# Reading a PSUM tile straight into VectorE instead of through a ScalarE copy, in an eight-core Hawk/RWKV layer

## The chip, the cores and the metric

The kernel runs on all 8 NeuronCores of one Trainium2 chip. Each core takes one batch element (x is 8 x 4096 x 1024) with its own copy of all weights; the cores exchange nothing. The metric is the device time in microseconds of the slowest core.

## The reference

Both branches read the same layer-normalised input, and both are added to x:

```
xn = layernorm(x)                                   # over 1024 features
# Hawk branch, H = 1536
gate = xn @ Wg.T ;  u = xn @ Wi.T
y = causal depthwise conv(u, 4 taps) + conv_b
ig = sigmoid(y @ lru_Wi.T + bi) ;  rg = sigmoid(y @ lru_Wg.T + bg)
alpha = exp(-8 * softplus(lam) * rg)
beta  = sqrt(1 - alpha**2 + 1e-6)
h = scan over time: h = alpha * h + beta * ig * y
hawk = (gelu(gate) * h) @ Wo.T
# RWKV channel mix, D = 1024
xr, xk = token-shift mixes of xn
r = sigmoid(xr @ W_r.T) ;  k = relu(xk @ W_k.T)**2
ffn = r * (k @ W_v.T)
out = x + hawk + ffn
```

## The kernel before, in words

Features lie on the 128 partitions, time along the free dimension. The 4096 time steps go in 8 chunks of 512 (chunks 0 to 7 below), so D is 8 tiles of 128x512 and H is 12. Matmul operands are bf16, PSUM tiles are float32 and fill one of eight banks, `pb0` to `pb7`. Every matrix product is a call of `mm_group` (L290): 8 or 12 matmuls that add up in one bank.

The instruction order on each engine is the order of the calls of `P.op`; the helper derives the semaphore waits from the trackers in `reads=` and `writes=`. Every engine works through its own list in order, so a waiting instruction holds up all that is behind it.

A chunk goes through these stages:

- **B**: u (12 groups, copied from PSUM by ScalarE, L415), the convolution on VectorE (L421 to L430) giving `y_bf`, tanh for r (L440), gelu (L447, into `gg_bf`).
- **C1, units 0 to 5**: per unit two groups of 12 matmuls, each closed by a tanh on ScalarE (L463 `ti_hf`, L469 `trg_hf`).
- **E1 woven with C2, units 0 to 5**: E1 is the W_k group with relu and square on ScalarE (L512, L515). C2 is the gate and the recurrence of one unit.
- **A of the next chunk** (the function `mid`): layer norm and token shift.
- **C1, units 6 to 11**.
- **E2 woven with C2, units 6 to 11**: `e2(0), c2(6), e2(1), c2(7), ... e2(5), c2(11), e2(6), e2(7)`. The change is in this stage.
- **D**: eight groups of 12 matmuls over all twelve `gg_bf` tiles into banks 4 to 7, each followed by an add into x on VectorE (L564) and a store issued from ScalarE's queue (L569). Behind it stand the loads of x for the chunk after next (L583).

C2 of one unit is, in this order: on ScalarE alpha (exp, L476), its square (L479), ln (L482), exp (L485), the last three in one `beta2` buffer; on VectorE `igs` = (ti + 1) * beta (L489); then `xbh` = igs * y (L493), the scan (L497), the copy of its last column to `hc` (L501) and the product into `gg_bf` (L504). In chunk 0 the steps L493, L501 and L504 run on VectorE; in chunks 1 to 7 they run on GpSimd (POOL).

E2 of one unit is a W_v group of 8 matmuls into bank 2 or 3 in turn, a ScalarE copy of the bank to `diff2` (L523), on VectorE `scr` = (tf + 1) * diff2 (L527) and an add of it into x (L530). A bank can be filled again once it has been read.

Weights: in chunk 0 each block comes as float32 into one of three staging places, is cast on VectorE just ahead of its product (L269) and stored as bf16 in DRAM. Later chunks load the bf16 blocks from there into a ring of 9 slots (L280).

Of the kernel before, what the change touches and what calls it, by code (L numbers as in the profile page):

```python
# [5 lines left out]
F32 = mybir.dt.float32  # L6
BF16 = mybir.dt.bfloat16
F16 = mybir.dt.float16
AF = mybir.ActivationFunctionType
ALU = mybir.AluOpType  # L10
# [99 lines left out]
def build_program(S, T):  # L110
# [21 lines left out]
    def sb(name, shape, dt):  # L132
        return stack.enter_context(nc.sbuf_tensor(name, shape, dt))
# [11 lines left out]
    ka_bf = sb("ka_bf", [128, ND * T], BF16)  # L145
    alpha2 = sb("alpha2", [128, 3 * T], F32)
    xbh2 = sb("xbh2", [128, 2 * T], F32)
    beta2 = sb("beta2", [128, 2 * T], F32)
    igs2 = sb("igs2", [128, 3 * T], F32)
    scr2 = sb("scr2", [128, 2 * T], F32)  # L150
    diff2 = sb("diff2", [128, 2 * T], F32)
# [16 lines left out]
    psum = [stack.enter_context(nc.psum_tensor(f"pb{i}", [128, T], F32))  # L168
            for i in range(8)]
# [6 lines left out]
    P = Prog()  # L176
# [8 lines left out]
    t_ti = [Tr() for _ in range(NH)]  # L185
    t_trg = [Tr() for _ in range(NH)]
    t_tf = [Tr() for _ in range(ND)]
# [2 lines left out]
    t_ka = [Tr() for _ in range(ND)]  # L190
    t_alpha = [Tr() for _ in range(3)]
    t_xbh = [Tr() for _ in range(2)]
    t_beta = [Tr() for _ in range(2)]
    t_igs = [Tr() for _ in range(3)]
    t_s2 = [Tr() for _ in range(2)]
    t_diff = [Tr() for _ in range(2)]
# [12 lines left out]
    t_ps = [Tr(psum=True) for _ in range(8)]  # L209
    t_scr = {nm: [Tr() for _ in range(nb)] for nm, (nb, K) in W_GEOM.items()}  # L210

    def xv(cc, j):
        b = ((cc % 2) * ND + j) * T
        return x_sb[:, b:b + T]
# [9 lines left out]
    def tile(t_buf, j):  # L224
        return t_buf[:, j * T:(j + 1) * T]

    def rot(buf, i):
        return buf[:, (i % 2) * T:((i % 2) + 1) * T]
# [4 lines left out]
    def rot3(buf, i):  # L233
        return buf[:, (i % 3) * T:((i % 3) + 1) * T]
# [49 lines left out]
    def mm_group(ps_i, slot, K, rhs_views, rhs_trs, extra_reads=()):  # L284
        nk = K // 128
        rsv = ring_view(slot, K)
        for kh in range(nk):
# [10 lines left out]
         reads=[], writes=[t_cv], sem="cd0", inc=16)  # L298
    for j in range(ND):
        P.op("sync",  # L300
             lambda e, o=xv(0, j), ap=x_d.ap()[j * 128:(j + 1) * 128, 0:T]:
             e.dma_start(o, ap),
             reads=[], writes=[t_x[0][j]], sem=f"xd{j}", inc=16)
    P.op("vector", lambda e: e.memset(ones_bf[:], 1.0), writes=[t_ones])
    P.op("vector", lambda e: e.memset(ones_r[:], 1.0), writes=[t_onesr])
    t_cb = Tr()
# [8 lines left out]
         reads=[t_cv], writes=[t_sh])  # L315
    P.op("scalar", lambda e: e.activation(s_half[:], s_half[:], AF.Ln, bias=1.0),
         reads=[], writes=[t_sh])
    P.op("scalar", lambda e: e.activation(s_half[:], s_half[:], AF.Copy, scale=-4.0),
         reads=[], writes=[t_sh])
    P.op("scalar", lambda e: e.activation(bi_h[:], cv_sb[:, 72:84], AF.Copy, scale=0.5),  # L320
         reads=[t_cv], writes=[t_bih])
    P.op("scalar", lambda e: e.activation(bg_h[:], cv_sb[:, 84:96], AF.Copy, scale=0.5),
         reads=[t_cv], writes=[t_bgh])
# [130 lines left out]
    def plan_CE(c, mid=None):  # L454
        def plan_c1(j):
            P.scope = f"C1_{c}_{j}"
            pi = (4, 6, 2)[j % 3]
            pr = (5, 7, 3)[j % 3]
            s = fetch_weight("lwi", j, c)
            mm_group(pi, s, H, y_views, t_y)  # L460
            P.op("scalar", lambda e, o=tile(ti_hf, j), p=psum[pi],
                 b=bi_h[:, j:j + 1]:
                 e.activation(o, p[:, :], AF.Tanh, bias=b, scale=0.5),  # L463
                 reads=[t_ps[pi], t_bih], writes=[t_ti[j]])
            s = fetch_weight("lwg", j, c)
            mm_group(pr, s, H, y_views, t_y)
            P.op("scalar", lambda e, o=tile(trg_hf, j), p=psum[pr],
                 b=bg_h[:, j:j + 1]:
                 e.activation(o, p[:, :], AF.Tanh, bias=b, scale=0.5),  # L469
                 reads=[t_ps[pr], t_bgh], writes=[t_trg[j]])  # L470

        def plan_c2(j):
            P.scope = f"C2_{c}_{j}"
            sh = s_half[:, j:j + 1]
            P.op("scalar", lambda e, o=rot3(alpha2, j), i=tile(trg_hf, j),
                 sh=sh: e.activation(o, i, AF.Exp, bias=sh, scale=sh),  # L476
                 reads=[t_trg[j], t_sh], writes=[t_alpha[j % 3]])
            P.op("scalar", lambda e, o=rot(beta2, j), i=rot3(alpha2, j):
                 e.activation(o, i, AF.Square),  # L479
                 reads=[t_alpha[j % 3]], writes=[t_beta[j % 2]])  # L480
            P.op("scalar", lambda e, o=rot(beta2, j), i=rot(beta2, j):
                 e.activation(o, i, AF.Ln, bias=cb[:, 0:1], scale=-1.0),  # L482
                 reads=[t_cb], writes=[t_beta[j % 2]])
            P.op("scalar", lambda e, o=rot(beta2, j), i=rot(beta2, j):
                 e.activation(o, i, AF.Exp, bias=cb[:, 2:3], scale=0.5),  # L485
                 reads=[t_cb], writes=[t_beta[j % 2]])
            P.op("vector", lambda e, o=rot3(igs2, j), i=tile(ti_hf, j),
                 b=rot(beta2, j):
                 e.scalar_tensor_tensor(o, i, 1.0, b, ALU.add, ALU.mult),  # L489
                 reads=[t_ti[j], t_beta[j % 2]], writes=[t_igs[j % 3]])  # L490
            pe_ = "vector" if c == 0 else "gpsimd"
            P.op(pe_, lambda e, o=rot(xbh2, j), i=rot3(igs2, j),
                 y=tile(y_bf, j): e.tensor_mul(o, i, y),  # L493
                 reads=[t_igs[j % 3], t_y[j]], writes=[t_xbh[j % 2]])
            P.op("vector", lambda e, o=rot3(igs2, j), a=rot3(alpha2, j),
                 b=rot(xbh2, j), i=hc[:, j:j + 1]:
                 e.tensor_tensor_scan(o, a, b, i, ALU.mult, ALU.add),  # L497
                 reads=[t_alpha[j % 3], t_xbh[j % 2], t_hc],
                 writes=[t_igs[j % 3]])
            P.op(pe_, lambda e, o=hc[:, j:j + 1],  # L500
                 i=rot3(igs2, j)[:, T - 1:T]: e.tensor_copy(o, i),  # L501
                 reads=[t_igs[j % 3]], writes=[t_hc])
            P.op(pe_, lambda e, o=tile(gg_bf, j), h=rot3(igs2, j):
                 e.tensor_mul(o, o, h),  # L504
                 reads=[t_igs[j % 3]], writes=[t_gg[j]])

        def plan_e1(j):
            P.scope = f"E1_{c}_{j}"
            s = fetch_weight("wk", j, c)
            mm_group(0 + j % 2, s, D, xk_views, t_xk)  # L510
            P.op("scalar", lambda e, o=rot(scr2, j), p=psum[0 + j % 2]:
                 e.activation(o, p[:, :], AF.Relu),  # L512
                 reads=[t_ps[0 + j % 2]], writes=[t_s2[j % 2]])
            P.op("scalar", lambda e, o=tile(ka_bf, j), i=rot(scr2, j):
                 e.activation(o, i, AF.Square, scale=0.7071067811865476),  # L515
                 reads=[t_s2[j % 2]], writes=[t_ka[j]])

        def plan_e2(j):
            P.scope = f"E2_{c}_{j}"
            s = fetch_weight("wv", j, c)  # L520
            mm_group(2 + j % 2, s, D, ka_views, t_ka)
            P.op("scalar", lambda e, o=rot(diff2, j), p=psum[2 + j % 2]:
                 e.activation(o, p[:, :], AF.Copy),  # L523
                 reads=[t_ps[2 + j % 2]], writes=[t_diff[j % 2]])
            P.op("vector", lambda e, o=rot(scr2, j), i=tile(tf_hf, j),
                 v=rot(diff2, j):
                 e.scalar_tensor_tensor(o, i, 1.0, v, ALU.add, ALU.mult),  # L527
                 reads=[t_tf[j], t_diff[j % 2]], writes=[t_s2[j % 2]])
            P.op("vector", lambda e, o=xv(c, j), i=rot(scr2, j):
                 e.tensor_add(o, o, i),  # L530
                 reads=[t_s2[j % 2]], writes=[t_x[c % 2][j]])

        def weave(aa, bb):
            out = []
            na, nb = len(aa), len(bb)
            i = k = 0
            while i < na or k < nb:
                if i < na:
                    out.append(aa[i]); i += 1
                if k < nb:  # L540
                    out.append(bb[k]); k += 1
            return out

        for j in range(6):
            plan_c1(j)
        for unit in weave([(plan_e1, j) for j in range(ND)],
                          [(plan_c2, j) for j in range(6)]):
            unit[0](unit[1])
        if mid is not None:
            mid()  # L550
        for j in range(6, NH):
            plan_c1(j)
        for unit in weave([(plan_e2, j) for j in range(ND)],
                          [(plan_c2, j) for j in range(6, NH)]):
            unit[0](unit[1])
# [20 lines left out]
    for c in range(NCH):  # L576
        if c + 1 < NCH:
            for j in range(ND):
                P.op("scalar",
                     lambda e, o=xv(c + 1, j),  # L580
# [3 lines left out]
                     reads=[], writes=[t_x[(c + 1) % 2][j]],  # L584
# [3 lines left out]
        def mid():  # L588
            for j in range(3):
                plan_casts(c + 1, j)  # L590
            plan_A(c + 1)
# [63 lines left out]
```

How the kernel before makes its waits and increments, by code:

```python
                def body(e):  # L98
                    for waits, fn, s, inc in entries:
                        for ws, wv in waits:
                            e.wait_ge(sems[ws], wv)
                        if fn is not None:
                            ins = fn(e)
                            ins.then_inc(sems[s], inc)
```

## Time and profile before

| | us |
|---|---|
| median of 3 runs | 2092.14 (2091.38 to 2094.92) |
| the profiled execution, its own time | 2092.86 |
| span in that execution, slowest core (core 5) | 2091.2 |
| spans of the eight cores | 2080.1 to 2091.2 |
| busy: PE / VectorE / ScalarE / POOL | 1520.6 / 941.9 / 765.6 / 357.5 |
| PE idle before matmuls on `ka_bf` (E2) | 116.0 |
| PE idle before matmuls on `gg_bf` (D) | 101.7 |

The idle figures say how long TensorE stood before instructions of a group. PE busy is a modelled length: two matmuls in flight overlap in it. All cores run the same program within 0.6%, at a mean granted TensorE clock of 0.870 to 0.877 of full speed. In the stages the clock takes two levels, 1.2 GHz and 2.4 GHz (0.50 and 1.00 in the view of stretches).

### The profile page before, as it was taken

Reading aid. Unit: us, or ns where it says so; the run is one execution under the profiler, and the core shown is the slowest. Engines: PE = TensorE matmul, PEld = TensorE weight load, DVE = VectorE, ACT = ScalarE, POOL = GpSimd, SP = SyncE. Lnnn points to the kernel's source line nnn. Section 1 sums busy time; section 2 is a strip of 40 time slices with the busy share of each in tenths; the row PEclk is TensorE's granted clock in tenths of the full one; section 3 lists DMA queues with packets and bytes.
Section 4 is the critical chain, followed back from the end, with each engine's and each line's share of the span. In section 5 each row is a group of like instructions: output and inputs, shape, how many; then the busy total and the mean of one; then the engine's idle time right before and its main releaser. Section 6 shows DMA issues by size and latency. Waiting matters only on the chain.

```text
span 2091.2 us, 22929 instructions; the slowest of 8 cores (2080.1 to 2091.2 us)
## 1 busy us (share of the span) xinstructions
PE 1520.6 (73%) x6304; PEld 628.3 (30%) x6304; DVE 941.9 (45%) x1256; ACT 765.6 (37%) x1174; POOL 357.5 (17%) x524
## 2 busy tenths in 40 slices
PE   1457334437969699769968697859967897869886
PEld 0122111113423243224423243324423342324332
DVE  7542235344325560655236451656056532656125
ACT  2111331221364334541375135442375136423452
POOL 0121001001031200330032111230042103120122
PEclk7779667769988899889989899889989898989998
DMA  4569324538533364226523464236523553335442
GB/s 112 181 191 315 127 76 153 161 104 282 171 98 93 101 200 141 74 86 196 162 78 117 133 191 116 67 98 196 153 80 108 172 166 99 95 114 165 128 116 71
DMA packets 117260, 286.79 MB, mean 137 GB/s; under 512 B 13712, under 2 KB 13712, under 8 KB 117136
## 3 DMA queue, kind: packets, MB, share of 16 engines
q1 hardware_dynamic: 93456, 228.69, 37.6%
q10 hardware_dynamic: 17280, 31.46, 4.5%
q0 software_dynamic: 6400, 25.17, 2.9%
q8 instruction: 55, 0.90, 0.2%
q14 instruction: 69, 0.57, 0.1%
HBM read 243.33 MB, written 41.94 MB: 136 GB/s over the span
## 4 chain that ended last, share of the span: by engine, by line
PE 53%; DVE 12%; issue 11%; ACT 10%; DMA 7%; POOL 4%; ACTq 2%; DVEq 0%; POOLq 0%; SPq 0%
PE pb L290 50%; POOL xbh L493 3%; DVE igs L497 2%; DVE igs L489 2%; DVE ring L269 2%; DMA ring<-lwi 2%; ACT alpha L476 2%; ACT beta L482 2%; ACT beta L479 1%; ACTq L583 1%; DVE scr L527 1%; DMA wi_s<-ring 1%; PE pb L349 1%; DMA wr_s<-ring 1%; PE pb L353 1%
## 5 line engine op out<-in xcount | busy, mean ns | idle before, releaser
L290 PE MATMUL pb<-y_bf,ring 128*128 128x512 bf16 x2304 | 516.5, 386 | 45.2 <-DVE ring L269 45.2
L290 PE MATMUL pb<-xn_bf,ring 128*128 128x512 bf16 x1536 | 343.5, 381 | 59.0 <-DVE ring L269 44.9
L290 PEld LDWEIGHTS pb<-y_bf,ring 128*128 128x128 bf16 x2304 | 226.9, 99 | 338.6 <-issue 81.0
L489 DVE SCALAR_TENSOR_TENSOR igs<-ti_hf,beta 128x512 f32<-128x512 f16 x96 | 73.8, 769 | 457.4 <-ACT beta L485 457.3
L290 PE MATMUL pb<-gg_bf,ring 128*128 128x512 bf16 x768 | 193.2, 412 | 101.7 <-POOL gg_bf L504 85.6
L290 PE MATMUL pb<-xk_bf,ring 128*128 128x512 bf16 x512 | 151.3, 454 | 127.6 <-ACT scr L512 70.9
L290 PE MATMUL pb<-ka_bf,ring 128*128 128x512 bf16 x512 | 143.2, 435 | 116.0 <-ACT diff L523 60.1
L290 PEld LDWEIGHTS pb<-xn_bf,ring 128*128 128x128 bf16 x1536 | 149.1, 98 | 251.4 <-issue 73.8
L415 ACT ACTIVATE u_bf<-pb 128x512 bf16<-128x512 f32 x96 | 55.5, 600 | 375.3 <-PE pb L290 218.5
L497 DVE TENSOR_TENSOR_SCAN igs<-alpha,hc,xbh 128x512 f32<-128x512 f32 x96 | 123.3, 1284 | 147.6 <-POOL xbh L493 146.3
L493 POOL TENSOR_TENSOR xbh<-igs,y_bf 128x512 f32<-128x512 f32 x84 | 96.9, 1153 | 542.1 <-DVE igs L489 542.1
L426 DVE SCALAR_TENSOR_TENSOR scr<-u_bf,cv_sb,scr 128x512 f32<-128x512 bf16 x192 | 144.3, 751 | 20.5 <-DVE scr L421 0.5
L290 PE MATMUL pb<-xr_bf,ring 128*128 128x512 bf16 x512 | 116.3, 385 | 43.0 <-DVE ring L269 39.4
L290 PEld LDWEIGHTS pb<-gg_bf,ring 128*128 128x128 bf16 x768 | 79.6, 104 | 214.9 <-issue 140.8
L469 ACT ACTIVATE trg_hf<-pb,bg_h 128x512 f16<-128x512 f32 x96 | 66.0, 687 | 182.2 <-PE pb L290 182.2
L463 ACT ACTIVATE ti_hf<-pb,bi_h 128x512 f16<-128x512 f32 x96 | 66.0, 687 | 179.2 <-PE pb L290 179.1
L290 PEld LDWEIGHTS pb<-xk_bf,ring 128*128 128x128 bf16 x512 | 53.0, 109 | 223.0 <-issue 185.6
L269 DVE CAST ring<-ring 128x1024 bf16<-128x1024 f32 (+1 forms) x80 | 63.2, 797 | 124.0 <-PE pb L290 77.9
L290 PEld LDWEIGHTS pb<-ka_bf,ring 128*128 128x128 bf16 x512 | 51.6, 106 | 205.6 <-issue 165.6
L433 POOL COPY u_bf<-u_bf 128x3 bf16<-128x3 bf16 x96 | 34.8, 363 | 446.0 <-DVE y_bf L430 422.2
L564 DVE TENSOR_TENSOR x_sb<-x_sb,pb 128x512 f32<-128x512 f32 x64 | 44.0, 687 | 128.2 <-PE pb L290 128.2
L447 ACT ACTIVATE gg_bf<-pb 128x512 bf16<-128x512 f32 x96 | 57.3, 597 | 119.7 <-PE pb L290 112.8
(73 smaller groups left out, 1449.0 us busy)
## 6 DMA issues: line engine op xcount, KB each, us to landing
ring<-lwi_s SPq DMA_DIRECT2D x84, 384.0 KB, 3.3
ring<-lwg_s SPq DMA_DIRECT2D x84, 384.0 KB, 3.4
ring<-wi_s SPq DMA_DIRECT2D x84, 256.0 KB, 3.0
ring<-wg_s SPq DMA_DIRECT2D x84, 256.0 KB, 2.6
ring<-wo_s SPq DMA_DIRECT2D x56, 384.0 KB, 3.3
out<-x_sb ACTq DMA_DIRECT2D x64, 256.0 KB, 2.7
x_sb<-x ACTq DMA_DIRECT2D x56, 256.0 KB, 9.1
ring<-wr_s SPq DMA_DIRECT2D x56, 256.0 KB, 3.3
```

The source lines that it names most:

```text
L269: P.op("vector", lambda e, o=rsv, i=stage: e.tensor_copy(o, i), reads=[t_ring[2 * q], t_ring[2 * q + 1]], writes=[t_ring[s]])
L290: return e.matmul(p[:, :], rsv[:, kh * 128:(kh + 1) * 128], v, start=st, stop=sp)
L415: e.activation(o, p[:, :], AF.Copy),
L426: e.scalar_tensor_tensor(o, i, w, s2, ALU.mult, ALU.add),
L447: e.activation(o, p[:, :], AF.Gelu),
L463: e.activation(o, p[:, :], AF.Tanh, bias=b, scale=0.5),
L469: e.activation(o, p[:, :], AF.Tanh, bias=b, scale=0.5),
L476: sh=sh: e.activation(o, i, AF.Exp, bias=sh, scale=sh),
L489: e.scalar_tensor_tensor(o, i, 1.0, b, ALU.add, ALU.mult),
L493: y=tile(y_bf, j): e.tensor_mul(o, i, y),
L497: e.tensor_tensor_scan(o, a, b, i, ALU.mult, ALU.add),
L564: e.tensor_add(o, o, p[:, :]),
```

## The change

The E2 stage no longer copies the PSUM tile to SBUF on ScalarE: the VectorE multiply reads the bank itself. So one ScalarE instruction goes for each of the 64 E2 units, and the bank is released by VectorE instead of ScalarE. Apart from that `beta2` gets a third buffer.

```
-    beta2 = sb("beta2", [128, 2 * T], F32)
+    beta2 = sb("beta2", [128, 3 * T], F32)
...
-    t_beta = [Tr() for _ in range(2)]
+    t_beta = [Tr() for _ in range(3)]
...
-            P.op("scalar", lambda e, o=rot(beta2, j), i=rot3(alpha2, j):
+            P.op("scalar", lambda e, o=rot3(beta2, j), i=rot3(alpha2, j):
                  e.activation(o, i, AF.Square),
-                 reads=[t_alpha[j % 3]], writes=[t_beta[j % 2]])
+                 reads=[t_alpha[j % 3]], writes=[t_beta[j % 3]])
...
             mm_group(2 + j % 2, s, D, ka_views, t_ka)
-            P.op("scalar", lambda e, o=rot(diff2, j), p=psum[2 + j % 2]:
-                 e.activation(o, p[:, :], AF.Copy),
-                 reads=[t_ps[2 + j % 2]], writes=[t_diff[j % 2]])
             P.op("vector", lambda e, o=rot(scr2, j), i=tile(tf_hf, j),
-                 v=rot(diff2, j):
-                 e.scalar_tensor_tensor(o, i, 1.0, v, ALU.add, ALU.mult),
-                 reads=[t_tf[j], t_diff[j % 2]], writes=[t_s2[j % 2]])
+                 p=psum[2 + j % 2]:
+                 e.scalar_tensor_tensor(o, i, 1.0, p[:, :], ALU.add,
+                                        ALU.mult),
+                 reads=[t_tf[j], t_ps[2 + j % 2]], writes=[t_s2[j % 2]])
```

The other uses of `beta2` (L482, L485, L489) change from two to three buffers in the same way.

ScalarE in the E2 stage of chunk 0: first the order before (the last tanh of C1, then the copy of e2(0), the four steps of c2(6), the copy of e2(1)).

```order
L469 ACTIVATE trg_hf<-pb,bg_h 128x512 [waits sem_tensor]
L523 ACTIVATE diff<-pb 128x512 [waits sem_tensor,sem_vector]
L476 ACTIVATE alpha<-trg_hf,s_half 128x512 [waits sem_scalar]
L479 ACTIVATE beta<-alpha 128x512 [waits sem_scalar]
L482 ACTIVATE beta<-beta,cb 128x512 [waits sem_scalar]
L485 ACTIVATE beta<-beta,cb 128x512 [waits sem_scalar]
L523 ACTIVATE diff<-pb 128x512 [waits sem_tensor,sem_vector]
```

The same place after the change:

```order
L463 ACTIVATE ti_hf<-pb,bi_h 128x512 [waits sem_tensor]
L469 ACTIVATE trg_hf<-pb,bg_h 128x512 [waits sem_tensor]
L476 ACTIVATE alpha<-trg_hf,s_half 128x512 [waits sem_scalar]
L479 ACTIVATE beta<-alpha 128x512 [waits sem_scalar]
```

No instruction of ScalarE in this stage waits for TensorE any more once the last tanh is done.

VectorE in the E2 stage of the chunks 1 to 7, before (`scr` is the multiply, `x_sb` the add, the first `igs` is L489, the second the scan):

```order
L405 SCALAR_TENSOR_TENSOR xk_bf<-diff,cv_sb,xn_bf 128x512
L527 SCALAR_TENSOR_TENSOR scr<-tf_hf,diff 128x512 [waits sem_scalar]
L530 TENSOR_TENSOR x_sb<-x_sb,scr 128x512 [waits sem_vector]
L489 SCALAR_TENSOR_TENSOR igs<-ti_hf,beta 128x512 [waits sem_scalar]
L497 SCALAR_TENSOR_TENSOR igs<-alpha,hc,xbh 128x512 [waits sem_gpsimd,sem_vector]
L527 SCALAR_TENSOR_TENSOR scr<-tf_hf,diff 128x512 [waits sem_scalar]
```

And after:

```order
L405 SCALAR_TENSOR_TENSOR xk_bf<-diff,cv_sb,xn_bf 128x512
L524 SCALAR_TENSOR_TENSOR scr<-tf_hf,pb 128x512 [waits sem_tensor]
L528 TENSOR_TENSOR x_sb<-x_sb,scr 128x512 [waits sem_vector]
L489 SCALAR_TENSOR_TENSOR igs<-ti_hf,beta 128x512 [waits sem_scalar]
L497 SCALAR_TENSOR_TENSOR igs<-alpha,hc,xbh 128x512 [waits sem_gpsimd,sem_vector]
L524 SCALAR_TENSOR_TENSOR scr<-tf_hf,pb 128x512 [waits sem_tensor]
```

VectorE keeps its order. The multiply has another source, another line number (L524; the add is L528) and waits for TensorE instead of ScalarE.

## Rows read from the trace of the kernel before

**Rows 1.** The chain that ended last, whole execution: start us, us, what.

```profile
528.44 64.28 PE pb L290 x296
...
939.76 21.22 PE pb L290 x85
...
2067.32 20.65 PE pb L290 x85
```

**Rows 2.** Timeline, entry of E2 in chunk 2: start us, us, engine, instruction, idle before.

```profile
899.39 0.69 ACT L469 ACTIVATE trg_hf<-pb,bg_h 128x512 f16<-128x512 f32 x1 [1.90 <-PE pb L290]
...
901.67 0.80 ACT L476 ACTIVATE alpha<-trg_hf,s_half 128x512 f32<-128x512 f16 x1
...
906.21 0.69 DVE L489 SCALAR_TENSOR_TENSOR igs<-ti_hf,beta 128x512 f32<-128x512 f16 x1 [2.84 <-ACT beta L485]
```

**Rows 3.** Timeline, one turn of VectorE and POOL in that stage.

```profile
925.31 1.28 DVE L497 TENSOR_TENSOR_SCAN igs<-alpha,hc,xbh 128x512 f32<-128x512 f32 x1 [1.48 <-POOL xbh L493]
...
926.51 0.67 DVE L527 SCALAR_TENSOR_TENSOR scr<-tf_hf,diff 128x512 f32<-128x512 f16 x1
926.73 0.49 POOL L501 COPY hc<-igs 128x1 f32<-128x1 f32 x1 [1.59 <-DVE igs L497]
927.18 1.15 POOL L504 TENSOR_TENSOR gg_bf<-gg_bf,igs 128x512 bf16<-128x512 bf16 x1
...
927.28 1.60 DVE L530 TENSOR_TENSOR x_sb<-x_sb,scr 128x512 f32<-128x512 f32 x1
...
928.81 0.68 DVE L489 SCALAR_TENSOR_TENSOR igs<-ti_hf,beta 128x512 f32<-128x512 f16 x1
```

**Rows 4.** Timeline, POOL and VectorE elsewhere in chunk 2.

```profile
832.67 0.18 POOL L501 COPY hc<-igs 128x1 f32<-128x1 f32 x1 [1.59 <-DVE igs L497]
832.80 1.16 POOL L504 TENSOR_TENSOR gg_bf<-gg_bf,igs 128x512 bf16<-128x512 bf16 x1
...
868.78 1.27 POOL L393 TENSOR_TENSOR xn_bf<-diff,rb_sb 128x512 bf16<-128x512 f32 x1 [11.76 <-DVE diff L384]
869.34 0.69 DVE L388 TENSOR_TENSOR xn_bf<-diff,pb 128x512 bf16<-128x512 f32 x1
```

**Rows 5.** Timeline, TensorE's last E2 group and start of D, chunk 2.

```profile
922.47 1.89 PE L290 MATMUL pb<-ka_bf,ring 128*128 128x512 bf16 x8 [3.04 <-ACT diff L523]
...
924.19 2.10 PE L290 MATMUL pb<-gg_bf,ring 128*128 128x512 bf16 x9
...
938.46 1.15 POOL L504 TENSOR_TENSOR gg_bf<-gg_bf,igs 128x512 bf16<-128x512 bf16 x1
```

**Rows 6.** Stretches of 2 us: PE, PEld, DVE, ACT, POOL busy, PEclk, DMA, GB/s.

```profile
943.00:945.00 2.00, 2.00 (x6) 0.76 (x5) 0.00 (x0) 0.00 (x0) 0.00 (x0) 0.50 0.35 131
945.00:947.00 2.00, 2.00 (x11) 0.80 (x9) 0.69 (x1) 0.00 (x0) 0.00 (x0) 0.93 0.20 28
```

**Rows 7.** Timeline, E2 of chunk 0.

```profile
379.01 0.69 ACT L469 ACTIVATE trg_hf<-pb,bg_h 128x512 f16<-128x512 f32 x1 [2.64 <-PE pb L290]
...
381.70 0.80 ACT L476 ACTIVATE alpha<-trg_hf,s_half 128x512 f32<-128x512 f16 x1
...
406.46 0.60 ACT L523 ACTIVATE diff<-pb 128x512 f32<-128x512 f32 x1 [8.08 <-PE pb L290]
...
410.26 0.69 DVE L489 SCALAR_TENSOR_TENSOR igs<-ti_hf,beta 128x512 f32<-128x512 f16 x1 [1.61 <-ACT beta L485]
...
414.75 3.57 PE L290 MATMUL pb<-ka_bf,ring 128*128 128x512 bf16 x8 [8.44 <-DVE ring L269]
...
461.51 0.69 DVE L527 SCALAR_TENSOR_TENSOR scr<-tf_hf,diff 128x512 f32<-128x512 f16 x1 [4.56 <-ACT diff L523]
...
462.92 0.95 DVE L269 CAST ring<-ring 128x1536 bf16<-128x1536 f32 x1
```

**Rows 8.** DMA issues: queue, count, KB each, median us to landing.

```profile
ring<-wv SPq DMA_DIRECT2D x8, 512.0 KB, 5.4
```

**Rows 9.** Who waited for whom: us in total, times, longest.

```profile
ACT beta L479 <- DVE igs L489: 8.8, 13, 1.0
```

More of the change, by code:

```diff
@@ L477, in plan_c2 @@
                  reads=[t_trg[j], t_sh], writes=[t_alpha[j % 3]])
-            P.op("scalar", lambda e, o=rot(beta2, j), i=rot3(alpha2, j):
+            P.op("scalar", lambda e, o=rot3(beta2, j), i=rot3(alpha2, j):
                  e.activation(o, i, AF.Square),
-                 reads=[t_alpha[j % 3]], writes=[t_beta[j % 2]])
-            P.op("scalar", lambda e, o=rot(beta2, j), i=rot(beta2, j):
+                 reads=[t_alpha[j % 3]], writes=[t_beta[j % 3]])
+            P.op("scalar", lambda e, o=rot3(beta2, j), i=rot3(beta2, j):
                  e.activation(o, i, AF.Ln, bias=cb[:, 0:1], scale=-1.0),
-                 reads=[t_cb], writes=[t_beta[j % 2]])
-            P.op("scalar", lambda e, o=rot(beta2, j), i=rot(beta2, j):
+                 reads=[t_cb], writes=[t_beta[j % 3]])
+            P.op("scalar", lambda e, o=rot3(beta2, j), i=rot3(beta2, j):
                  e.activation(o, i, AF.Exp, bias=cb[:, 2:3], scale=0.5),
-                 reads=[t_cb], writes=[t_beta[j % 2]])
+                 reads=[t_cb], writes=[t_beta[j % 3]])
             P.op("vector", lambda e, o=rot3(igs2, j), i=tile(ti_hf, j),
-                 b=rot(beta2, j):
+                 b=rot3(beta2, j):
                  e.scalar_tensor_tensor(o, i, 1.0, b, ALU.add, ALU.mult),
-                 reads=[t_ti[j], t_beta[j % 2]], writes=[t_igs[j % 3]])
+                 reads=[t_ti[j], t_beta[j % 3]], writes=[t_igs[j % 3]])
             pe_ = "vector" if c == 0 else "gpsimd"
```

## The prediction, written before the changed kernel had run

> **What bounds the kernel now.** I read the chain of waits first. In every chunk it follows TensorE through B and C1, leaves it for the E2 stage, and comes back at the start of D: the row of 85 matmuls at 939.76 is D without its first eleven, and there is one such row in each of the chunks 1 to 7 [rows 1]. So what delays the start of that row delays the chunk, and the next chunk has nothing else to wait for. The timeline then shows what is done before it. The chain enters E2 through ScalarE: the last tanh of C1, the copy of e2(0), then the four steps of c2(6), on which the first `igs` (L489) waits [rows 2]. From there it runs in a circle between VectorE and POOL: `igs`, `xbh`, scan, then the multiply and the add of E2, then the next `igs` [rows 3]. The `igs` at 906.21 and the one at 928.81 are four turns apart, (928.81 - 906.21) / 4 = 5.65 us a turn [rows 2, 3]. ScalarE is ahead of this circle and TensorE too: its last E2 group started at 922.47, and the first nine matmuls of D were done soon after 924.19, while the last `gg_bf` was written at 938.46 + 1.15 [rows 5]. TensorE stands while VectorE and POOL finish.
>
> Chunk 0 is another case. There the cast of the next weight block stands on VectorE behind each c2, so each turn is one serial path: cast, 8 matmuls, copy, then on ScalarE the four steps of c2 behind the copy, then VectorE [rows 7].
>
> **The change, part by part.**
>
> *Entry of E2, chunks 1 to 7.* The copy goes, so alpha of c2(6) can follow the tanh, which ended at 899.39 + 0.69 = 900.08; it started at 901.67 [rows 2]. ScalarE's steps behind it keep their lengths, so the first `igs` comes 1.6 us earlier. That is shorter than the 2.84 us VectorE idled for it, and the multiply of e2(0) needs only its own group, which is done by then.
>
> *The turn, chunks 1 to 7.* The copy was not in the circle, so taking it away shortens no turn by itself. What may shorten it is the source of the multiply. POOL's copy of one column to `hc` took 0.49 us in this stage, where it ran beside the multiply, and 0.18 us elsewhere, where VectorE stood [rows 3, 4]; it ends with the multiply, as if POOL could not read while VectorE reads two SBUF tiles. The add then takes 1.60 us because it starts beside `gg_bf` on POOL and gets through only when that is done [rows 3]. The other way round, L388 has one source in PSUM; it started at 869.34 in the middle of a POOL product (868.78 to 870.05), and neither was longer than its usual [rows 4]. The new multiply has one source in PSUM, like L388. So I take `hc` at 0.18, `gg_bf` 0.31 us earlier, and the add and the next `igs` 0.31 us earlier. Bounds: 0 (the multiply is another instruction than L388) to 0.31 us a turn; I take 0.31, from the nearest row. The turns between scan(6) and scan(11) are five, and the last `hc` ahead of gg(11) is a sixth: 6 x 0.31 = 1.9 us.
>
> The Trainium skill, "SBUF — State Buffer", Who interferes with whom, says the same of the mechanism: a VectorE instruction with at most one SBUF input, outside the two-port modes, does not contend with GpSimd. By that rule, which the L388 row agrees with, the term is 1.9 us a chunk; a lock held whatever the source would make it 0.
>
> *Length of the multiply.* L527 took 0.67 us from SBUF; L388, with a source in PSUM, 0.69, while TensorE was writing other banks [rows 3, 4]. I cost it at nothing; 0.02 us in some 50 multiplies on the path is 1 us, kept in the range. Against the change speaks the Trainium skill, "VectorE: DVE Perf Modes", The TRN2 errata: its table gives VectorE 58 cycles and the elements from SBUF, 120 and the elements from PSUM. An estimate from that page: 62 cycles at 0.96 GHz, 0.065 us for each multiply on the path, some 3.3 us in all. The trace shows a third of it, and the measurement decides.
>
> *The start of D.* gg(11) ends 1.6 + 1.9 = 3.5 us earlier, so the row of 85 could start at 939.76 - 3.5 = 936.3. But TensorE is no longer far ahead: a bank of E2 is now released by the multiply, in the circle. Group 7 needs the multiply of e2(5), which was at 926.51 + 5.65 = 932.16 and comes 1.6 + 4 x 0.31 = 2.8 earlier; with its 0.7 group 7 starts at 930.1, not 922.47. Behind it stand the eleven matmuls of D that do not need gg(11): 19 in one piece. At full clock one takes 64.28 / 296 = 0.217 us [rows 1]. At the low level, 8 took 3.57 against 1.89 [rows 5, 7]: 0.21 us more for each, 0.427. The clock has been low at such restarts: D's first matmuls ran at 0.50 until about 945.3 [rows 6]. How long it stays low I read from the rows of 85: at full clock they would take 18.45 us, they took 20.65 (lowest) to 21.22 (highest), so 2.2 to 2.8 us lost, and at half speed that is 4.4 to 5.5 us of low clock after a restart. Counted from 930.1, 10 to 13 matmuls go at 0.427, the rest at 0.217: the piece ends at 936.4 to 936.9. So the row of 85 starts at about 936.6, 3.15 us earlier, nearly together with gg(11).
>
> And it starts on a clock that is already up: the low stretch now lies over the group and the eleven, beside work of VectorE and POOL. D gets the 2.2 to 2.8 us back, 2.5 on average. Per chunk 3.15 + 2.5 = 5.65, times 7: 39.6 us.
>
> *Chunk 0.* The entry gains as above: alpha at 379.01 + 0.69 = 379.70 instead of 381.70, 2.0 us [rows 7]. In the five turns behind it, from the end of a group to `igs` took 410.26 - 406.46 = 3.80 us, through the copy and ScalarE's four steps. Now those steps wait for no group and are done before; what is left is multiply and add, 462.92 - 461.51 = 1.41 us. That is 2.39 us a turn, 12.0 in five. The last two units, e2(6) and e2(7), lose the copy alone: 0.60 and a hand-over, together 1.3 us. Sum 15.3 us. It needs the weight block in time: a load lands 5.4 us after its issue [rows 8], three are ahead, and a turn is still over 9 us.
>
> *Third beta buffer.* ScalarE waited 8.8 us in all for a free one [rows 9], always ahead of the circle. Without the copy it is further ahead. Worth nothing.
>
> *Sum.* 39.6 + 15.3 = 54.9 us. The profiled execution took 2092.9 with a span of 2091.2; it stands 0.7 above the median. 2092.9 - 54.9 = 2038.0, and on the footing of the median **2037 us**.
>
> **The rivals.**
>
> *No gain on the shared port.* The multiply still holds POOL up. Then gg(11) ends 1.6 us earlier and TensorE is ready before; 1.6 + 2.5 = 4.1 a chunk, 28.7 + 15.3 = 44.0: 2048 us. For it: the row that speaks is of another instruction. Chance 0.12.
>
> *The clock gives nothing back.* The clock stays low through group 7 and the eleven and through as much of D as now. The 19 end at 930.1 + 19 x 0.427 = 938.2: 1.6 us a chunk, 11.2 + 15.3 = 26.5: 2066 us. For it: in the circle TensorE works 8 matmuls a turn, as thin a load as it ever has. Against it: every restart in the rows of 85 was over within 5.5 us. Chance 0.12.
>
> *Chunk 0 keeps its pace*, because something else there (a staging load, the cast) was as late: only the entry and the last two copies, 3.3 us instead of 15.3: 2049 us. Against it: casts wait for nothing but their place in VectorE's list. Chance 0.04.
>
> *More than forecast*: the clock is up already in group 7 and D starts with gg(11): 3.5 + 2.8 = 6.3 a chunk, 44.1, and 16 in chunk 0: 2032 us. Chance 0.07.
>
> *Slower: the bank is held too long.* Place: group 7 and the head of D, which now stand behind VectorE's circle. Price: each us that the clock stays low costs half a us. With the 19 ending at 938.2, D would end at 938.2 + 18.45 + half of the low time t in it; before it ended at 939.76 + 21.22 = 960.98. Even there t must pass 8.7 us, and 13 us with chunk 0's 15.3 us shared over seven chunks, to make the kernel slower. If D ran low throughout, 85 x 0.427 = 36.3 us, a chunk would cost 13.5 us more: 2092 + 94 - 15 = 2171 us. Against it: 5.5 us was the longest read. Chance 0.03.
>
> *No change*: something between the parts gives all of it back. Chance 0.02.
>
> **How the numbers follow.** The forecast has 0.60; its own range is 2031 to 2044 (entry 1.5 to 1.7 us, clock 2.2 to 2.8, start of D 2.9 to 3.5, the PSUM read up to 1). Adding the two rivals at 2048 and 2049, and "more", gives 0.83; some of the clock rival lies between 2048 and 2066. Range 2027 to 2058. About 4 us (0.2%) is what a measurement can tell from no change. Faster 0.95, same 0.02, slower 0.03.
>
> **What would show it.** `hc` at 0.18 and a turn of 5.3 us in E2; the first `igs` of E2 5.2 us after the start of the last tanh, where it was 906.21 - 899.39 = 6.8; the last E2 group running straight into D; rows of 85 in 18.5 us; turns of about 9.5 us in chunk 0 where they were 12; ScalarE never waiting for TensorE in E2. I am wrong if the multiply is over 0.7 us, if `hc` stays at 0.49, or if D starts with the clock at 0.50.

## The result and the profile after

| | before | after |
|---|---|---|
| median | 2092.14 us (2089.86 to 2094.92, 7 runs) | 2032.00 us (2028.28 to 2041.59, 8 runs) |
| ratio of the two | | 0.9716, 95% interval 0.9697 to 0.9734 |
| spans of the eight cores | 2080.1 to 2091.2 | 2013.7 to 2029.8 |
| the profiled execution, its own time | 2092.86 | 2031.32 |

The medians here and below leave out executions in which the cores of a die showed a lower granted clock (one of eight of the kernel before, 2289 us).

The change made the kernel 2.8% faster, some 60 us; 2037 was forecast. To see where they are I took from the timelines of all eight cores, in each chunk, the start of the last tanh of C1 and of the first and the last add of D. Means over the cores:

| us | before | after | difference | forecast |
|---|---|---|---|---|
| chunk 0, start to last tanh | 376.2 | 377.8 | +1.6 | 0 |
| chunk 0, last tanh to first add of D | 89.9 | 73.5 | -16.4 | -15.3 |
| chunk 0, D | 31.9 | 31.9 | 0 | 0 |
| chunks 1 to 7, last tanh to first add of D | 294.6 | 270.2 | -24.4 | -22.0 |
| chunks 1 to 7, D, first to last add | 135.9 | 118.9 | -17.0 | -17.5 |
| chunks 1 to 7, all the rest | 1153.5 | 1147.0 | -6.5 | 0 |

The differences add up to 62.7 us, by which the mean span of the cores fell; the span of the slowest core fell by 61.4.

The timeline of the changed kernel's slowest core (core 0), E2 of chunk 2, beside [rows 2, 3]. Columns: start us, us, engine, instruction, idle before.

```profile
880.24 0.69 ACT L469 ACTIVATE trg_hf<-pb,bg_h 128x512 f16<-128x512 f32 x1 [1.90 <-PE pb L290]
...
880.82 0.80 ACT L476 ACTIVATE alpha<-trg_hf,s_half 128x512 f32<-128x512 f16 x1
...
885.36 0.69 DVE L489 SCALAR_TENSOR_TENSOR igs<-ti_hf,beta 128x512 f32<-128x512 f16 x1 [1.90 <-ACT beta L485]
...
904.93 0.66 DVE L524 SCALAR_TENSOR_TENSOR scr<-tf_hf,pb 128x512 f32<-128x512 f16 x1
905.14 0.18 POOL L501 COPY hc<-igs 128x1 f32<-128x1 f32 x1 [1.59 <-DVE igs L497]
...
905.84 3.47 PE L290 MATMUL pb<-ka_bf,ring 128*128 128x512 bf16 x8 [3.65 <-DVE scr L524]
906.91 0.68 DVE L489 SCALAR_TENSOR_TENSOR igs<-ti_hf,beta 128x512 f32<-128x512 f16 x1
...
911.33 2.46 PE L290 MATMUL pb<-ka_bf,ring 128*128 128x512 bf16 x8 [2.01 <-DVE scr L524]
912.24 0.68 DVE L489 SCALAR_TENSOR_TENSOR igs<-ti_hf,beta 128x512 f32<-128x512 f16 x1
...
913.58 22.18 PE L290 MATMUL pb<-gg_bf,ring 128*128 128x512 bf16 x94
...
915.94 1.16 POOL L504 TENSOR_TENSOR gg_bf<-gg_bf,igs 128x512 bf16<-128x512 bf16 x1
```

Alpha follows the tanh at once; from that tanh to the first `igs` is 5.12 us, where it was 6.82. The copy of one column takes 0.18 us beside the multiply, where it took 0.49; the multiply itself, from PSUM, 0.66. Two `igs` are 912.24 - 906.91 = 5.33 us apart, where it was 5.65. And the last E2 group (911.33) runs into D (913.58) without a break: D is one row of 94 recorded matmuls of its 96, and the last `gg_bf` tile, done at 915.94 + 1.16 = 917.10, falls inside it. From there to the row's end at 935.76 it is 18.66 us, 0.15 of it a hand-over as before the change (939.76 - 939.61): 18.5 us for the last 85 matmuls, where it was 21.22. Stretches of this piece (columns as in [rows 6]):

```profile
909.00:911.00 2.00, 0.32 (x1) 0.00 (x0) 1.86 (x2) 0.00 (x0) 0.53 (x2) 0.98 0.22 48
911.00:913.00 2.00, 1.67 (x7) 0.76 (x8) 1.90 (x2) 0.00 (x0) 0.77 (x1) 0.87 0.45 157
913.00:915.00 2.00, 2.00 (x6) 0.75 (x5) 0.61 (x1) 0.00 (x0) 1.15 (x1) 0.50 0.01 4
915.00:917.00 2.00, 2.00 (x9) 0.71 (x7) 1.90 (x3) 0.00 (x0) 1.19 (x2) 0.77 0.35 127
917.00:919.00 2.00, 1.95 (x10) 0.90 (x10) 1.90 (x4) 0.00 (x0) 0.11 (x1) 1.00 0.20 14
```

The clock (PEclk) is up when the last E2 group starts, falls within that group, is up again before 917 and stays up: 1.00 from 917 to 919, where the first stretch of [rows 6] has 0.50. In D it is up in every chunk of every core: in the 56 cases (8 cores, 7 chunks) TensorE ran at 1.2 GHz for 5.0 us of D on average before the change, and for none after it.

E2 of chunk 0 in the same trace, beside [rows 7]:

```profile
402.66 3.57 PE L290 MATMUL pb<-ka_bf,ring 128*128 128x512 bf16 x8 [5.98 <-DVE ring L269]
...
406.34 0.69 DVE L524 SCALAR_TENSOR_TENSOR scr<-tf_hf,pb 128x512 f32<-128x512 f16 x1 [3.83 <-PE pb L290]
...
407.74 0.68 DVE L489 SCALAR_TENSOR_TENSOR igs<-ti_hf,beta 128x512 f32<-128x512 f16 x1
...
412.21 3.57 PE L290 MATMUL pb<-ka_bf,ring 128*128 128x512 bf16 x8 [5.98 <-DVE ring L269]
...
447.10 1.67 PE L290 MATMUL pb<-ka_bf,ring 128*128 128x512 bf16 x7 [2.55 <-DVE ring L269]
```

A turn is 9.55 us, and `igs` starts 1.40 us after the multiply instead of 3.80 us after the copy: ScalarE's steps are done before. The last row, the group of e2(7), is a fast one: it took 1.67 us, where 3.57 us was the rule. The row of 7 is a group of 8 with one record missing.

### The profile page after: what moved, and what is told of

Its sections match the earlier page's. It is cut to its first block, busy times and chain, and to the rows that moved or that the text cites. A ratio compares the mean times of both kernels' runs of the same rounds, so it can differ in the third digit from the quotient of the medians.

```text
span 2029.8 us, 22546 instructions; the slowest of 8 cores (2013.7 to 2029.8 us)
## 1 busy us (share of the span) xinstructions
PE 1515.2 (75%) x6179; PEld 629.5 (31%) x6304; DVE 928.3 (46%) x1256; ACT 731.2 (36%) x1110; POOL 345.0 (17%) x524
## 4 chain that ended last, share of the span: by engine, by line
PE 54%; DVE 12%; issue 11%; ACT 9%; DMA 7%; POOL 4%; ACTq 2%; DVEq 0%; POOLq 0%; SPq 0%
PE pb L290 51%; POOL xbh L493 4%; DVE igs L497 2%; DVE igs L489 2%; DVE ring L269 2%; ACT alpha L476 1%; DVE scr L524 1%; ACTq L581 1%; ACT beta L482 1%; ACT beta L479 1%; DMA wi_s<-ring 1%; PE pb L349 1%; DMA lwi_s<-ring 1%; DMA wr_s<-ring 1%; DMA ring<-lwi 1%
## 5 line engine op out<-in xcount | busy, mean ns | idle before, releaser
L290 PE MATMUL pb<-xn_bf,ring 128*128 128x512 bf16 x1509 | 342.1, 381 | 57.8 <-DVE ring L269 44.8
L489 DVE SCALAR_TENSOR_TENSOR igs<-ti_hf,beta 128x512 f32<-128x512 f16 x96 | 73.6, 766 | 443.5 <-ACT beta L485 443.4
L290 PE MATMUL pb<-ka_bf,ring 128*128 128x512 bf16 x501 | 164.9, 490 | 137.6 <-DVE scr L524 96.2
L290 PE MATMUL pb<-gg_bf,ring 128*128 128x512 bf16 x752 | 176.0, 391 | 17.4 <-DVE ring L269 15.3
L290 PEld LDWEIGHTS pb<-ka_bf,ring 128*128 128x128 bf16 x512 | 56.1, 115 | 242.7 <-issue 212.5
L504 POOL TENSOR_TENSOR gg_bf<-gg_bf,igs 128x512 bf16<-128x512 bf16 x84 | 99.0, 1179 | 0.4 <-issue 0.4
```

What stands on the lines that cost most here:

```text
L290: return e.matmul(p[:, :], rsv[:, kh * 128:(kh + 1) * 128], v, start=st, stop=sp)
```

## The experiments

All are compared with the kernel before on the same chip; its median there was 2094.5 to 2097.3 us, so the ratio is the better measure. "Rest" is the last line of the table above. The code cuts are not whole; `...` stands for what is left out.

**1. The third beta buffer alone.**

```
-    beta2 = sb("beta2", [128, 2 * T], F32)      # in the kernel before
+    beta2 = sb("beta2", [128, 3 * T], F32)
...
```

> The kernel before with the third beta buffer alone; the ScalarE copy stays. My theory: ScalarE's waits for a free beta buffer were 8.8 us in all and lay ahead of the circle of VectorE and POOL, so nothing changes: within 3 us of the kernel before, about 2092 us. Rival: the buffer carries a part of the gain, in the first C2 half (woven with E1, where ScalarE sets the pace), and explains the 6 us that the changed kernel gained outside E2 and D: then 2085 to 2088 us.

The other uses of `beta2` change with it. Measured: 2094.1 us, ratio 1.0008 (0.9973 to 1.0042). E2 of the chunks 1 to 7 took 294.6 us, as before, the rest 1153.3. The buffer is worth nothing, and it is not the 6.5 us.

**2. The PSUM source alone.**

```
-    beta2 = sb("beta2", [128, 3 * T], F32)      # in the changed kernel
+    beta2 = sb("beta2", [128, 2 * T], F32)
...
```

> The changed kernel with two beta buffers again, so the PSUM source alone. My theory: the whole gain is here, about 2032 us, ratio 0.971, as in the full change. Rival: without the copy ScalarE runs further ahead and now needs the third buffer; in chunk 0, where a turn is 9.6 us, two would still do, but if not, the first igs of a turn waits and the time is 2038 us or more.

Measured: 2031.7 us, ratio 0.9691 (0.9652 to 0.9730). The stages are those of the changed kernel: 73.4 in chunk 0, 270.3 and 118.8 in the others. All of the gain comes with the edit of E2, the copy gone and the multiply reading the bank.

**3. Chunk 0 alone.**

```
+            if c == 0:     # multiply reads the bank, no copy
...
+            else:          # copy and multiply as before
...
```

> The kernel before with the PSUM source in chunk 0 only; the chunks 1 to 7 keep copy and SBUF source. My theory: only chunk 0's E2 gets shorter, from 89.9 to about 73.5 us, so 2092.5 - 16.4 = 2076 us. Rival: chunk 0's shortening is partly eaten by the weight loads and stores behind it (D of chunk 0, the first load of bf16 weights), then 2080 to 2088 us.

Measured: 2077.6 us, ratio 0.9918 (0.9897 to 0.9938), 17 us less. Chunk 0's E2 took 73.7 us, every other stage what it took before, but for 2 us more ahead of it. So the term adds up by itself and nothing behind it takes it back.

**4. The copy put back, unread.** It separates ScalarE's order from the multiply's source.

```
+            P.op("scalar", lambda e, o=rot(diff2, j), p=psum[2 + j % 2]:
+                 e.activation(o, p[:, :], AF.Copy),
+                 reads=[t_ps[2 + j % 2]], writes=[t_diff[j % 2]])
```

> The changed kernel with the ScalarE copy put back, its result unread: the multiply still reads PSUM. ScalarE's order is that of before. My theory: what depended on ScalarE's order is lost: 16 us in chunk 0 and 1.6 us at the entry of E2 in each of seven chunks (11 us), while hc at 0.18 us, the turn of 5.33 us and the start of D on a full clock stay: 2032 + 27 = 2059 us. Rival: the gain came from fewer instructions on ScalarE and nothing from the source; then it is at the time of before, 2092 us.

Measured: 2064.8 us, ratio 0.9846 (0.9797 to 0.9894). Chunk 0's E2 was back at 89.3 us, the others' at 282.6 (12.4 above the changed kernel, 1.8 a chunk), D at 121.3. The timeline of E2, chunk 2, core 5:

```profile
890.72 0.60 ACT L523 ACTIVATE diff<-pb 128x512 f32<-128x512 f32 x1 [1.09 <-PE pb L290]
891.21 0.80 ACT L476 ACTIVATE alpha<-trg_hf,s_half 128x512 f32<-128x512 f16 x1
...
895.75 0.69 DVE L489 SCALAR_TENSOR_TENSOR igs<-ti_hf,beta 128x512 f32<-128x512 f16 x1 [2.78 <-ACT beta L485]
...
899.11 0.66 DVE L527 SCALAR_TENSOR_TENSOR scr<-tf_hf,pb 128x512 f32<-128x512 f16 x1
899.33 0.18 POOL L501 COPY hc<-igs 128x1 f32<-128x1 f32 x1 [1.59 <-DVE igs L497]
```

Alpha waits behind the copy again, and the first `igs` with it: 6.85 us behind the start of the last tanh on average, as before the change. But `hc` stays at 0.18 us. Expected 2059; the 6 us above it are the 2.4 us of D, 1.2 us in E2 and the rest. The 2.4 us are not the clock in D, which was up in all 56 cases. In 23 of them TensorE was late: of the eleven matmuls ahead of the last `gg_bf` tile it had run six to eight when that tile was done, and D took 17.8 us from the first to the last add there, 16.97 elsewhere. The rival (all by fewer instructions on ScalarE) would be at 2092 and is refuted.

**5. The same waits, another source.** The multiply waits for the W_v group and releases its bank as in the changed kernel, but reads an SBUF tile that is there already; W_v's product is left out of the result.

```
-                 p=psum[2 + j % 2]:
-                 e.scalar_tensor_tensor(o, i, 1.0, p[:, :], ALU.add,
+                 p=rot(diff2, j):
+                 e.scalar_tensor_tensor(o, i, 1.0, p, ALU.add,
...
```

> The changed kernel with the multiply reading an SBUF tile that is already there instead of the bank; it still waits for the W_v group and releases the bank as in the changed kernel. It leaves W_v's product out of the result. No copy on ScalarE. My theory (two SBUF sources hold POOL's one-column copy up): hc back at 0.49 us, the turn back at 5.65 us, so 1.5 to 1.9 us more in each of seven chunks and nothing in chunk 0, where POOL does none of it: 2032 + 12 = 2044 us. Rival: the turn got shorter because ScalarE's copies were gone; then the turn stays at 5.33 us and the time at 2032 us.

Measured: 2043.6 us (3 runs, 2040.9 to 2050.7), ratio 0.9745 (0.9698 to 0.9793). Its timeline of chunk 2, core 5:

```profile
886.51 0.67 DVE L524 SCALAR_TENSOR_TENSOR scr<-tf_hf,diff 128x512 f32<-128x512 f16 x1
886.73 0.49 POOL L501 COPY hc<-igs 128x1 f32<-128x1 f32 x1 [1.59 <-DVE igs L497]
...
888.81 0.68 DVE L489 SCALAR_TENSOR_TENSOR igs<-ti_hf,beta 128x512 f32<-128x512 f16 x1
...
894.46 0.68 DVE L489 SCALAR_TENSOR_TENSOR igs<-ti_hf,beta 128x512 f32<-128x512 f16 x1
```

0.49 us and a turn of 5.65 us are back, with no copy on ScalarE. E2 took 282.7 us, 12.5 or 1.8 a chunk above the changed kernel (forecast for this term: 1.9); chunk 0 73.8 and D 118.8, as in it. This is the cleanest of the runs: of ScalarE's copies there are none in either, and only where the operand lies differs. The Trainium skill, "SBUF — State Buffer", Who interferes with whom, has it that a VectorE instruction with at most one SBUF input, outside the two-port modes, does not contend with GpSimd. This case's traces agree: `hc` took 0.18 us beside the PSUM multiply and 0.49 us beside the SBUF one.

**6. Four banks for E2.** TensorE may run ahead again.

```
-            mm_group(2 + j % 2, s, D, ka_views, t_ka)
+            pv = (2, 3, 0, 1)[j % 4]
+            mm_group(pv, s, D, ka_views, t_ka)
...
```

> The changed kernel with four PSUM banks for E2 (2, 3, 0, 1 in turn) instead of two. TensorE can run four groups ahead of the multiplies again, so its last E2 group and the head of D no longer run straight into D. My theory (D gained 2.4 us a chunk because the low-clock restart moved in front of the last gg tile): gg(11) still comes as early, but TensorE has stood before D, D takes 19.4 us again instead of 17.0, and the kernel is slower than the changed one by about 7 x 2.2 = 15 us: 2047 us. Rival: D got shorter for another reason (adds or stores better placed), or TensorE stays at full clock: then 2032 us or less.

Measured: 2054.8 us, ratio 0.9796 (0.9759 to 0.9833). TensorE and POOL in chunk 2, core 5:

```profile
903.79 2.10 PE L290 MATMUL pb<-gg_bf,ring 128*128 128x512 bf16 x9
908.36 0.38 PE L290 MATMUL pb<-gg_bf,ring 128*128 128x512 bf16 x1 [2.47 <-POOL gg_bf L504]
913.69 0.59 PE L290 MATMUL pb<-gg_bf,ring 128*128 128x512 bf16 x1 [4.95 <-POOL gg_bf L504]
919.02 21.07 PE L290 MATMUL pb<-gg_bf,ring 128*128 128x512 bf16 x85 [4.75 <-POOL gg_bf L504]
```

E2 took 270.2 us, exactly as in the changed kernel, but D 136.4 instead of 118.9: 2.5 us a chunk. TensorE had its work done early, stood, and took 21.07 us for the 85 matmuls, as in [rows 1]; on average 5.1 us of D were at the low clock. More buffers made the kernel slower, since they moved idle time to just ahead of the work that counts. The last 8 us above the expected 2047 are in the rest (1156.3 us), most of them between the end of D and the first tanh of B (181.7 us instead of 173.5); I can't name their cause.

**7. `xbh` on VectorE in all chunks.** A try to shorten the turn further.

```
-            P.op(pe_, lambda e, o=rot(xbh2, j), i=rot3(igs2, j),
+            P.op("vector", lambda e, o=rot(xbh2, j), i=rot3(igs2, j),
...
```

> The changed kernel with xbh = igs * y on VectorE in all chunks; hc and the gg product stay on POOL. By the rows igs to scan takes 2.15 us through POOL and took 1.6 us on VectorE in chunk 0, so a turn should fall from 5.33 to about 4.8 us, 2.7 to 3.2 us in each of seven chunks, and about 1.5 us more where the first C2 half ends: 25 to 30 us in all, 2003 to 2007 us. Rival: VectorE then reaches its own limit or the product on POOL is held up by the extra two-source instruction: no gain, 2032 us.

Measured: 2007.2 us, ratio 0.9555 (0.9508 to 0.9602). A turn in chunk 2, core 5:

```profile
898.04 0.68 DVE L489 SCALAR_TENSOR_TENSOR igs<-ti_hf,beta 128x512 f32<-128x512 f16 x1
...
902.81 0.68 DVE L489 SCALAR_TENSOR_TENSOR igs<-ti_hf,beta 128x512 f32<-128x512 f16 x1
```

4.77 us a turn; E2 took 246.2 us, 3.4 a chunk less than in the changed kernel. From the first relu of E1 to the first tanh of C1 behind A the seven chunks took 318.1 us instead of 326.1.

**8. E1's square as a product with the bank, on VectorE** (on top of 7).

```
-            P.op("scalar", lambda e, o=tile(ka_bf, j), i=rot(scr2, j):
-                 e.activation(o, i, AF.Square, scale=0.7071067811865476),
+            P.op("vector", lambda e, o=tile(ka_bf, j), i=rot(scr2, j),
+                 p=psum[0 + j % 2]:
+                 e.scalar_tensor_tensor(o, i, 0.5, p[:, :], ALU.mult,
+                                        ALU.mult),
...
```

> On top of the version with xbh on VectorE: the same idea in E1. ScalarE keeps the relu into SBUF, its square goes, and VectorE multiplies the relu (SBUF) by the bank itself (PSUM), times 0.5. In the first C2 half ScalarE sets the pace, 4.3 us a turn of which the square is 0.63. My theory: a turn falls to about 3.65 us, some 4 us in each of seven chunks, and 4 us in chunk 0: 2007 - 32 = 1975 us. Rival: VectorE, with four instructions a turn and POOL's product between them, becomes the bound at 4.3 us: 2007 us.

Measured: 2000.7 us, ratio 0.9545 (0.9509 to 0.9580), not told apart from 7. The expectation (1975) failed. The first C2 half, chunk 2, core 5:

```profile
809.57 1.16 POOL L504 TENSOR_TENSOR gg_bf<-gg_bf,igs 128x512 bf16<-128x512 bf16 x1
...
809.80 1.48 DVE L489 SCALAR_TENSOR_TENSOR igs<-ti_hf,beta 128x512 f32<-128x512 f16 x1
...
813.96 1.48 DVE L489 SCALAR_TENSOR_TENSOR igs<-ti_hf,beta 128x512 f32<-128x512 f16 x1
```

A turn is 4.16 us, not 3.65: `igs` has two SBUF sources and takes 1.48 us instead of 0.68 when it starts beside POOL's product. With it VectorE's four instructions fill the turn (1.48 + 0.69 + 1.28 + 0.66 = 4.11 us), which is the rival: ScalarE was relieved and VectorE became the bound. From the first relu of E1 to the first tanh of C1 behind A it took 318.2 us in all, against 318.1 in 7.

**9. The product into `gg_bf` on VectorE too** (on top of 7).

```
-            P.op(pe_, lambda e, o=tile(gg_bf, j), h=rot3(igs2, j):
+            P.op("vector", lambda e, o=tile(gg_bf, j), h=rot3(igs2, j):
...
```

> On top of the version with xbh on VectorE: the product into gg_bf on VectorE as well; POOL keeps the one-column copy. It tells whether hand-overs to POOL or the work itself make the turn. My theory: the turn is now VectorE's own work, and 5.06 us by chunk 0's rows (0.80 + 0.80 + 1.39 + 0.07 + 0.60 + 0.80 + 0.60) against 4.77 us, since the product no longer runs beside the PSUM multiply: about 2 us a chunk slower, 2020 us. Rival: hand-overs were the cost, then it is faster than 2007 us.

Measured: 2016.4 us (3 runs, 2011.5 to 2020.4), ratio 0.9614 (0.9574 to 0.9654); E2 256.4 us, 1.5 a chunk more than in 7, with a turn of 5.0 us as expected. In this stage POOL is worth using for the product, which runs beside the PSUM multiply; `xbh`, which VectorE has to wait for, is better on VectorE.

**10. The loads of x from SP's queue.**

```
-                P.op("scalar",
+                P.op("sync",
                      lambda e, o=xv(c + 1, j),
...
```

> The changed kernel with the loads of x issued from SP's queue instead of ScalarE's. It asks where the 6 us come from that the change gained outside E2 and D: 2 of them lie between the end of D and the first copy of u, where ScalarE first issues eight loads (4.6 to 7.2 us) while four filled banks wait for it. My theory: that stretch falls from about 7 us to the 1.7 us of the last chunk, which has no loads, in six chunks: 2032 - 32 = 2000 us. Rival: the stretch is set by the DMA rings or by TensorE, or SP's loads of weights come late behind the loads of x: 2025 us or more.

Measured: 2090.6 us, ratio 0.9973 (0.9951 to 0.9996): the whole gain gone, in the rest (1207.1 us), between the end of D and the first tanh of B (236.7 us instead of 173.5). The expectation (2000) failed. I had not seen that these loads overwrite tiles whose stores are on their way. Who waited for whom in SP's queue (us in total, times, longest), here:

```profile
SPq L101 <- DMA out<-x_sb: 178.4, 49, 13.6
```

and in the changed kernel:

```profile
SPq L101 <- DMA out<-x_sb: 30.3, 8, 13.6
```

Those 8 are the waits for the last stores at the program's end. Up to 2060 us the view has

```profile
SPq L101 <- DMA out<-x_sb: 148.1, 41, 12.8
```

for this run, and no such line for the changed kernel up to 2010 us. SP works through its list in order, so all weights stand behind the waiting loads.

**11. The loads of x later on ScalarE's queue**, one behind each of the last eight copies of u.

```
+            if j >= 4 and c + 1 < NCH:
+                k = j - 4          # the load of x tile k, moved here
...
```

> The changed kernel with the eight loads of x still on ScalarE's queue but one each behind the last eight copies of u, instead of all ahead of the first. The trace of the variant with SP's queue showed that these loads wait for the stores of the result before them to land. My theory: that wait is what scatters by some us from kernel to kernel between the end of D and the first copy of u (6.0 us a chunk in the changed kernel, 6.3 before); without it the stretch is the 1.7 us of the last chunk, of which the groups behind give most back, since TensorE has 104 matmuls to do until the first tanh: end of D to that tanh 24 us instead of 25, in six chunks 6 to 9 us: 2023 to 2026 us. Rival: the issues cost as much behind the copies, or x then lands late for the next layer norm: 2032 us or more.

Measured: 2033.6 us (3 runs), ratio 0.9701 (0.9671 to 0.9730), not told apart from the change alone; 2023 to 2026 was expected. From the end of D to the first tanh of B it took 167.1 us in the seven chunks instead of 173.5, as expected; but from the first relu of E1 to the first tanh of C1 behind A it took 330.0 instead of 326.1, where nothing had been changed, and the way to the last tanh of chunk 0 4 us more. That way holds moved loads too, but without them it scattered from 376.2 to 381.0.

**12. All that had not hurt** (8 with the loads of 11).

> The version with xbh and E1's product on VectorE (2000.7 us) and the late loads of x together: if the two add, 2000.7 - 8 = 1993 us, the fastest of this study. Rival: the clock in B takes it back, 2000 us.

Measured: 1996.3 us, ratio 0.9526 (0.9498 to 0.9553), the lowest time of the study, 4.7% under the kernel before; 1993 was expected. Against 8 the intervals overlap; the rest was 1132.7 instead of 1138.2 us.

## Why the prediction was right

**What bounds the kernel** held: the gain lies where the chain went from the last tanh of C1 to D. Experiment 3 left each stage behind the part it touched as it was.

**Entry of E2** (1.6 us a chunk): measured 6.82 - 5.12 = 1.7. Experiment 4 took it back together with 16 us of chunk 0.

**The turn** (0.31 us, 1.9 a chunk), the boldest step, since it rested on another instruction's row [rows 4]: measured 0.32 in the timeline above and 0.30 on average, and experiment 5 alone gave 1.8 a chunk back by moving the source to SBUF.

**Length of the multiply** (nothing): 0.66 us. The table of the Trainium skill, "VectorE: DVE Perf Modes", The TRN2 errata, gives a PSUM source 62 cycles more; here it took no longer than from SBUF (0.67 us), and the measurement decides.

**The start of D** (3.15 us, held back 0.35 us by TensorE) was mis-sized: -24.4 us instead of -22.0. The last `gg_bf` tile came 3.48 us earlier, as forecast; the delay was wrong. I let the clock be low from the start of group 7 on, for 4.4 to 5.5 us. In the stretches above it is up at that start (0.98), behind a group 6 that still ran on the low clock (8 matmuls in 3.47 us); it falls within group 7 (2.46 us) and rises again in the head of D. Up to the last tile it was low for 2.6 us on average, and it was up at the start of group 7 in 45 of the 56 cases. In all but one of them TensorE was ready for the last tile when it came, or less than 0.1 us behind. Experiment 4 has the delay that I had charged.

**The clock in D** (2.5 us a chunk): measured 2.4, and experiment 6 lost 2.5 again with E2 and the last tile as they were. This pair, 17.0 us won and 17.5 us lost, shows that a restart costs little where it lies beside other engines' work.

**Chunk 0** (15.3 us): measured 16.4. The turns were right (9.55 us; 12.1 us in all, forecast 12.0). The entry gave 1.8 us instead of 2.0. What I missed is mainly the group of e2(7): it ran in part at the high clock, from its weights to its end 2.8 us on average of the cores instead of 3.6, and in 1.67 us on core 0, the core shown.

**Third beta buffer** (nothing): shown by experiments 1 and 2.

**The rest** (0, measured -6.5) was no part of the sum. 2.9 of it lie between the end of D and the first tanh of B (176.4 and 173.5 us), 3.7 between the first relu of E1 and the first tanh of C1 behind A (329.8 and 326.1). Kernels with the same code there took 172.7 (experiment 8) to 181.7 us (experiment 6) in the first stretch, and 323.0 (experiment 10) to 330.0 us (experiment 11) in the second, so both parts are within that scatter. In experiments 11 and 12, where the loads of x come later, the first stretch took 167.1 and 167.2 us: its scatter seems to lie in the issues of these loads, which experiment 11 does not prove. The cause stays open.

**The number.** The terms of the sum came to 57.8 us for a forecast of 54.9; the rest and the way to the last tanh of chunk 0 added 4.9 us on average of the cores that nothing in the prediction accounts for. That the time fell on the 2032 us of the rival "more than forecast" is in part luck: D did start with the last tile, as that rival had it, but its clock term (2.8 us, measured 2.4) was too high and unforeseen microseconds filled the gap.

## What to carry to other kernels

A PSUM operand need not be avoided on VectorE where GpSimd works beside it: here the multiply was no longer for it, and GpSimd's read ran on beside it, while the copy to SBUF took ScalarE's time, and the multiply that read the copy held GpSimd's read up until it was done. Ask of a removed instruction what stood behind it in its queue; here four steps of another branch did, and that was most of the gain in chunk 0. And ask of a deeper buffer where it puts TensorE's idle time: in experiment 6 TensorE finished early and stood, and its slow restart fell on the stage that sets the end.

## What the runs showed of the hardware that I had not expected

- The same one-column copy on GpSimd took 0.49 us beside a VectorE multiply with two SBUF sources and 0.18 us beside one with a PSUM source (experiment 5); in the other direction `igs` went from 0.68 to 1.48 us beside a GpSimd product (experiment 8).
- Doubling the banks of a stage cost 2.5 us a chunk through the clock alone (85 matmuls in 21.07 us).
- Eight loads a chunk put ahead of the weights on one queue cost 60 us; the queue stood 148.1 us in 41 waits for stores out of the tiles that they fill (experiment 10).
